# Causal zeros of a third pair by mask products, and two reorderings of ScalarE's copies in batch 0

**Profiler page.** How to read it: one execution, slowest core, us unless ns; L and a number is a source line. 1 busy time by engine, 2 the same in 40 slices (tenths; PEclk the granted TensorE clock), 3 DMA queues, 4 the chain that set the end, 5 groups by cost and what they waited for, 6 DMA issues and landing times.

```text
span 1051.8 us, 18640 instructions
## 1 busy us (share of the span) xinstructions
PE 941.8 (90%) x6444; PEld 813.4 (77%) x6460; DVE 759.4 (72%) x1521; ACT 471.5 (45%) x748; POOL 343.5 (33%) x565
## 2 busy tenths in 40 slices
PE   2779998888767999999589989999999999999995
PEld 2557776667646777777577989999999999999993
DVE  7658888887745699999896642667677676765766
ACT  5457657666443100000444222466666665662332
POOL 2344334454342577776431065000000000005332
PEclk9979999999877999999699999999999999999997
DMA  8443245543201233335200075487888878755333
GB/s 322 101 101 73 61 114 141 141 96 98 51 1 45 89 115 128 111 129 171 60 28 1 1 253 200 149 263 252 266 273 281 263 252 283 241 156 152 122 122 119
DMA packets 80593, 153.16 MB, mean 146 GB/s; under 512 B 7592, under 2 KB 35368, under 8 KB 80528
## 3 DMA queue, kind: packets, MB, share of 16 engines
q1 hardware_dynamic: 73104, 129.23, 39.8%
q0 software_dynamic: 7424, 23.08, 7.4%
HBM read 98.06 MB, written 33.11 MB: 125 GB/s over the span
## 4 chain that ended last, share of the span: by engine, by line
PE 37%; DVE 8%; POOL 3%; issue 2%; ACT 1%; DMA 1%; DVEq 0%
PE psum L2238 19%; PE psum L2271 12%; POOL xg L1641 3%; PE psum L2249 3%; PE psum L2165 2%; DVE hl L1973 1%; DVE stats L1831 1%; PE psum L2157 1%; DVE xs L1825 1%; DVE xl L1962 1%; DVE n L1843 0%; PE psum L2189 0%; DVE hr L1971 0%; DVE got L2022 0%; ACT hh L1715 0%
## 5 line engine op out<-in xcount | busy, mean ns | idle before, releaser
L1273 PE MATMUL psum<-kv,toep 128*128 128x288 f32 x640 | 155.4, 406 | 0.8 <-ACT cT L1171 0.8
L1273 PEld LDWEIGHTS psum<-kv,toep 128*128 128x128 f32 x640 | 121.5, 190 | 34.5 <-ACT cT L1171 1.0
L1650 POOL DMA_INDIRECT got<-yg,slot_i x32 | 32.3, 1011 | 344.1 <-DMA yg<-yout 302.4
L2238 PE MATMUL psum<-xh,wh_g 128*128 128x256 f32 (+1 forms) x384 | 111.7, 291 | 3.5 <-issue 3.5
L1715 ACT ACTIVATE hh<-hr 128x256 fp32r<-128x256 f32 (+1 forms) x96 | 40.1, 418 | 166.4 <-DVE hr L1971 166.4
L2238 PE MATMUL psum<-xl,wh_u 128*128 128x256 f32 (+1 forms) x384 | 108.9, 284 | 0.0
L2238 PE MATMUL psum<-xl,wh_g 128*128 128x256 f32 (+1 forms) x384 | 108.7, 283 | 0.0
L2238 PE MATMUL psum<-xh,wh_u 128*128 128x256 f32 (+1 forms) x384 | 108.6, 283 | 0.0
L2238 PE MATMUL psum<-xh,wl_u 128*128 128x256 f32 (+1 forms) x384 | 108.4, 282 | 0.0
L2238 PE MATMUL psum<-xh,wl_g 128*128 128x256 f32 (+1 forms) x384 | 108.2, 282 | 0.0
L635 DVE TENSOR_REDUCE cx<-psum 128x3 f32<-128x384 f32 x128 | 67.2, 554 | 39.5 <-PE psum L855 26.4
(11 more groups left out here) (318 smaller groups left out, 2502.5 us busy)
## 6 DMA issues: line engine op xcount, KB each, us to landing
stg_g<-in_wg SPq DMA_DIRECT2D x23, 704.0 KB, 5.5
stg_u<-in_wu SPq DMA_DIRECT2D x23, 704.0 KB, 5.6
stg_d<-in_wd SPq DMA_DIRECT2D x23, 512.0 KB, 4.0
xg<-zero SPq DMA_DIRECT2D x32, 312.0 KB, 3.7
toep<-krow SPq DMA_DIRECT2D x32, 256.0 KB, 3.4
xrow<-xg SPq DMA_DIRECT2D x16, 512.0 KB, 5.0
yg<-yout SPq DMA_DIRECT2D x16, 512.0 KB, 5.5
qst<-hi SPq DMA_DIRECT2D x48, 128.0 KB, 3.3
```

The costliest lines, as they stand in the source:

```text
L1273: ins = mm(psum[:, 4 * e + lb, :].rearrange("p (b n) -> p b n", n=YROW)[:, :, 0:PAIRN], toep[e][:, d], kv[e][:, mb * B:(mb + 1) * B, :], s ...
L1650: nc.gpsimd.indirect_dma_start(out=got[i % 2][:, t, w, :], out_offset=None, in_=yg_rows, in_offset=bass.IndirectOffsetOnAxis(slot_i[:, w, ...
L2238: ins = mm(psum[0:w, f, i * J:(i + 1) * J], ww[j.wp][i][:, k, f0:f0 + w], xx[j.xe][:, k, :], start=(k == 0 and ww is wh and xx is xh), sto ...
```

**Old kernel.**

| what | value |
|---|---|
| time, median of 3 runs | 1049.16 us (1047.33 to 1050.04) |
| the profiled execution: time, span | 1053.57 us, 1051.8 us |
| TensorE, VectorE, ScalarE, GpSimd busy, whole span | 90%, 72%, 45%, 33% |
| batch 2, 125.0 to 156.9 us: TensorE, VectorE, ScalarE, GpSimd busy | 28.30, 27.30, 21.21, 13.99 us of 31.9 |
| batch 0, 58.0 to 93.3 us: the same | 30.16, 20.04, 22.18, 12.55 us of 35.3 |
| granted TensorE clock: 58.0 to 93.3, 125.0 to 156.9, 286.4 to 325.0 us | 0.85, 1.00, 0.68 |
| one mask product of the scores (L892, L893) | 219 ns median, x64 |
| the four mask products of pair 1 in batch 2, first start to the scores' start | 126.64 to 126.84 us |
| TensorE's waits for GpSimd's masks, first stage | 28.7 us in 27 waits, its values' products (L915) |

**Reference program.**

```python
qkv = _bitlinear(x, w_qkv).reshape(B, N, 3, H, D)
q, k, v = (qkv[:, :, 0], qkv[:, :, 1], qkv[:, :, 2])
attn = jnp.einsum('bnhd,bmhd->bhnm', q, k) * SCALE
causal = jnp.tril(jnp.ones((N, N), dtype=bool))
attn = jnp.where(causal, attn, NEG)
attn = jax.nn.softmax(attn, axis=-1)
out = jnp.einsum('bhnm,bmhd->bnhd', attn, v).reshape(B, N, C)
return _bitlinear(out, w_proj)
```

**Patch.** ADDED goes from 2 to 3, so pair 2's causal zeros are added by four mask products in every batch and GpSimd masks five pairs instead of six; one reversed copy of the next stage's input moves from the last batch to the one before. In batch 0 the stack copies 1 and 2 of batch 1 stand behind exponential 3 and ahead of the values of pair 1. Before the batches, the high parts of batch 1 are copied ahead of its values.

```diff
-    ADDED = 2
+    ADDED = 3
...
                 elif b == B - 2:
                     pool.wait_ge(s_cin, 16 * (B - 4))
-                    reverse(range(0, 6))
+                    reverse(range(0, ADDED + 4))
...
                 exponential(b, 3)
+                if b == 0:
+                    copy_piece(1, 1, 1)
+                    copy_piece(1, 1, 2)
                 values_out(b, 1)
                 if b:
                     attn_columns(b - 1)
                 else:
                     weights_out(WT // 2 + 1)
-                if not final:
+                if b and not final:
                     copy_piece(b + 1, 1 - e, 1)
                 exponential(b, 4)
                 rows_out(b, 0)
                 values_out(b, 2)
-                if not final:
+                if b and not final:
                     copy_piece(b + 1, 1 - e, 2)
                 exponential(b, 5)
...
             max_columns(0)
+            high_in(1)
             for t in range(TB):
                 values_in(1, 1, t)
-            high_in(1)
             all_batches(batch)
```

**After the run.** Change in run time: -0.75%.

The changed kernel took 1042.1 us (median of 9 runs, 1041.03 to 1044.81), the kernel before 1051.04 us (9 runs, 1041.95 to 1054.39). The ratio is 0.9925, 95% interval 0.9902 to 0.9949: about 7.9 us less, between 5.4 and 10.3; the two medians differ by 8.9. The profiled spans are 1039.3 and 1051.8 us.

A forecast was written before the change was run, and what follows sets the result against it. TensorE was taken to set the pace in the first stage, VectorE close behind. Terms 1.9 + 2.2 + 5 x 1.2 + 1.5 - 0.6 - about 1 gave 10.0 us, so 1049.2 - 10.0 = 1039.2 us, range 1035.5 to 1044.

The forecast's parts named there:

- waits that reappear: First stage: about 1 us taken off the gain, for transfers of the stack's second half that land close to their use.
- both pauses of TensorE: Batch 0: 2.17 us ahead of the third scores, gain 1.9 us; 2.43 us ahead of the maxima, gain 2.2 us.
- a danger of filled pauses: Behind the stage: TensorE granted a lower clock later, losing 2 per cent of 725 us, 14 us: 1053 us; slower, chance 0.02.
- the second move: Batch 0: two stack copies of 1.05 us, behind exponential 3, fill 2.00 us of ScalarE's idle time; gain 2.2 us.
- the gain of a steady batch: Batches 1 to 5: mask products remove pair 2's 1.50 us wait; VectorE's 1.21 us idle before the residual limits gain to 1.2 us each.
- Batch 6: Pair 2's wait for GpSimd goes and VectorE quantises no later batch there, so the gain is 1.5 us.
- The cost of the added mask products: Four products, about 0.2 us a batch, mostly inside waits; 0.3 us each in batches 0 and 7, where pair 2 did not wait.

**Why the prediction was nearly right in sum and wrong in its parts.**

The time forecast was 1039.2 us, 10.0 us less; the measured time was 1042.1 us, by the ratio 7.9 us less. The direction and the range held, but in part by luck: the terms erred in opposite ways. Batch 0 was forecast to give 3.8 us and gave 6.0 in the traces, as a gain of the clock was left out; batches 1 to 6 were forecast to give 7.5 us, less 1 for waits that reappear, and gave about 2.5.

The main cause of the outcome is batch 0: in the traces it went from 36.3 us to 30.3 us, and the two reorderings alone brought it to 30.1 us and the whole kernel 5.7 us down. The forecast had both pauses of TensorE right, in place and cause: ScalarE's high parts held back the first exponential (2.17 us became 0.19), and the third stack copy held back the first product of the maxima (2.43 us became none). It gave them 4.1 us, less 0.3 for masks. What it left out is the granted clock. With the old order three traces have a lowered clock in batch 0 (0.85 to 0.90) and 35.9 to 37.7 us; with the new order three have 0.99 or 1.00 and 30.1 to 30.5. That idleness, and not ScalarE's order, lowers it was shown with products that nothing reads put into both pauses: with all waits kept the clock stayed at 1.00, batch 0 took 32.8 us and the kernel 4.2 us less. So of the 6 us some 3.3 are the clock's (36.1, the mean of two traces of the kernel before, less 32.8) and 2.7 the waits' (32.8 - 30.1). The forecast did name the clock, but the other way round: as a danger of filled pauses. In the one trace with the pauses filled it stayed at 2.4 GHz; behind six of seven empty pauses, in four traces, it fell to 1.2. The Trainium skill, page "TensorE: Matmul & The Clock Gate", Part 1: The HAM clock gate, says that "the default state is throttled, and activity releases the throttle"; the traces agree, with 0.86 granted in batch 0 around the pauses and 1.00 with products in them.

The 4.1 us for the two waits were also too much, against 2.7, and the step at fault is the second move, priced at 2.2 us. It was to fill 2.00 us in which ScalarE sat idle ahead of the copy of pair 1's values. That idle time was read in a stretch at the lower clock; in the four other traces that have the stack copies in their old places the clock was at full level there, and ScalarE was idle 0.45 or 0.46 us. The two copies take 2.12 us, so the copy of the values came later, and TensorE now waits 1.31 us for it.

The step that failed most is the gain of a steady batch. The forecast was 1.2 us in each of batches 1 to 5, limited by VectorE, which had been idle 1.21 us before its residual. The wait of 1.50 us for GpSimd did vanish, and VectorE's idle time with it: the residual came 1.5 us earlier, right behind VectorE's own rounding. But the batch did not hang on the residual. The first product of the maxima came only 0.45 us earlier (12.59 us into the batch before, 12.14 after), with a new wait of 0.96 us, and a batch shrank from 31.8 to 31.3 us (31.48 to 31.79 at full clock in five traces with GpSimd's masks for pair 2, 31.03 to 31.30 in the two with mask products and this order of copies). It waited for ScalarE's third stack copy, which in these batches still stood behind the rows and values of pair 2: with this copy alone moved ahead of them, the product came 0.73 us earlier with the residual in the same place, and the batch took 31.0 us. The trace of before already bounded the gain. The copy ended 12.03 us into the batch there, and where the product waits for this copy it starts 0.20 or 0.21 us behind the copy's end (76.29 and 76.50 us in batch 0 before). So with the copy in its place the product could not come before about 12.2. The forecast had used this very wait for batch 0 and not asked for it in batch 2. Its 1 us for waits that reappear was put on the transfers of the stack's second half; the wait that reappeared was this one, and larger: 5 x 1.2 us became about 2.0 (0.1 in batch 1, 0.46 in each of four).

Batch 6 was forecast to gain 1.5 us. At full clock it went from 30.6 to 30.2 or 29.9: 0.5 to 0.7 us. The same wait of 0.97 us stands there ahead of the maxima, but with the third copy moved ahead this batch took 29.9 us, no clear gain; what held it is open. The cost of the added mask products was small, as forecast: batch 0 took 30.29 us with them and 30.08 without. In the last batch none could be seen, as its stretch varied from 40.9 to 42.3 us in traces with the old masks and from 41.2 to 42.3 in those with the new. The rest of the program took 725.2 us before and 725.3 after, so no clock was lost there.

With the mask products alone, 4.0 us less were timed (0.8 to 7.1) where the traces show about 2.5. The traced spans differ by more than the times, 12.5 us: 2.3 us of it lie ahead of batch 0 and 1.6 each in batches 4 and 6, where the first trace had drops of the clock that the second trace of the same kernel does not have. And the 28.7 us of waits for GpSimd's masks in the table of before count the weight loads beside the matmuls that they belong to: the matmuls alone waited 12.9 us, in 13 waits.

**What to carry to other kernels.**

When a pause of TensorE is removed, price it twice: by its length, and by the lowered clock behind it; a look at the granted clock of the next few microseconds tells whether the second applies, and products that nothing reads, put into the pause, measure it without touching the order. Read the idle room of another engine where the clock is at its full level: 2.00 us at the lower level were 0.46 at the full one. When one wait is removed, list every semaphore of the next instruction that gates the batch and the time of each: the bracket names one, and the next latest (here a copy of 1.06 us on ScalarE) sets the gain. Batches of one loop need not have the same limit, so read one of each kind.

**What the hardware showed that was not expected.**

The clock was lowered behind most pauses of 1.8 to 2.7 us. In the three traces with the old order and in the one with the high parts moved alone there are seven such pauses in batch 0; behind six of them the clock was at its lower level for some microseconds, and in the seventh, the 2.43 us in the first trace, it stayed at 1.00. No pause in batch 0 of the changed kernel is longer than 1.31 us, and none is followed by a drop.

In later batches a drop also came now and then without any new pause. Batches 2 to 6 have five drops, which cost 0.6 to 1.6 us each, in the five traces with GpSimd's masks for pair 2 (25 batches) and none in the three with mask products (15 batches). Four of the five, those of 1.6 us, began within 0.3 us of the end of TensorE's wait of 1.5 us for pair 2's mask; the fifth began ahead of that wait, so it has another cause. As most such waits brought no drop, and no run put products into them, whether the mask products make these drops rarer is open.
